# The second attention of a four-layer model, rebuilt on 63 token coordinates and a row of ones, in 64x64 tiles

## What was changed

`CD` drops the last coordinate (which is minus the sum of the others) from every weight matrix, on the weight side. The row that comes free in the tokens (`XZ`) holds ones. Once, in the last image of the Nystrom attention, W_q W_k^T is made (`MM`), and with it the keys, values and queries' weights for 63 coordinates (`W2`, `WQ`). Per image, a query-side operand (`PR`) of 64 rows is made per head: 63 rows of -2 M x, and a last row with the squared norm of the query; the scores of a head are then one product over 64 rows, straight from the tokens. Two heads lie on the two halves of the rows, and every product is four 64x64 tiles (row half by column half). Keys are still made, for their norms alone, which VectorE now sums. The split into high and low parts is gone, all weights are plain fp32. The clamp writes into the tile in which the exponential is taken. The sum of the two accumulators and the residual are done by VectorE and GpSimd, the last image's by VectorE and ScalarE. The ring of score tiles goes from 4 units of one head to 3 units of two heads. The diff, cut to its core (the functions of before that it replaces stand above):

```diff
+    for o in (0, D):
+c[o:o + D - 1, C_DROP:C_DROP + D - 1] = np.eye(D - 1)
+c[o + D - 1, C_DROP:C_DROP + D - 1] = -1.0
...
-WH = sb("WH", [128, Y_W], F32R)
-WL = sb("WL", [128, Y_W], F32R)
+CD = sb("CD", [128, D])
+WV = sb("WV", [128, H * D])
+WQ = sb("WQ", [128, H * D])
+W2 = sb("W2", [128, 2, H, D])
...
+        def weights_turned():
+            pe.wait_ge(sem("cd"), 1)
+            for w in range(2):
+                for p in range(H // 2):
+                    c = (w * (H // 2) + p) * 128
+                    last = nc.tensor.matmul(PS[:, TAIL + 1, c // 2:c // 2 + D], MQ[0:D, c:c + 128], CD[0:D, :],
+                                            start=True, stop=True)
+            last.then_inc(sem("w_mm"), 1)
+        def weights_dropped(k, bank, src):
+            pe.wait_ge(sem("w_kept"), k)
+            if k == 1:
+                pe.wait_ge(sem("f_res"), upto(B - 2, 3, 3))
+            for half in HALVES:
+                last = nc.tensor.matmul(PS[half, bank, :], CD[half, :], src[half, :], start=True, stop=True)
+            last.then_inc(sem("w_mm"), 1)
+        def weights_paired():
+            pe.wait_ge(sem("w_kept"), 4)
+            for p in range(H // 2):
+                for half in HALVES:
+                    last = nc.tensor.matmul(PS[half, TAIL + 1, p * D:(p + 1) * D], WR_[half, 0, p, :], WR_[half, 1, p, :],
+                                            start=True, stop=True)
+            last.then_inc(sem("w_mm"), 1)
+        NORM = {1: (centred,), 5: (spreads,), 6: (weights_turned,),
+                7: (router, lambda: weights_dropped(1, TAIL, MQ[:, H * D:2 * H * D])),
+                8: (lambda: weights_dropped(2, TAIL + 1, WV),), 9: (lambda: weights_dropped(3, TAIL, MQ[:, 0:H * D]),),
+                10: (scales, weights_paired)}
...
+        def weights_kept(k):
+            act.wait_ge(sem("w_mm"), k + 1)
+            if k == 4:
+                last = nc.scalar.mul(MM[:, :], PS[:, TAIL + 1, 0:H // 2 * D], -2.0)
+            else:
+                dst = (WR_[:, :, :, :].rearrange("p w h d -> p (w h d)"), W2[:, 0, :, :].rearrange("p h d -> p (h d)"),
+                       W2[:, 1, :, :].rearrange("p h d -> p (h d)"), WQ[:, :])[k]
+                last = nc.scalar.copy(dst, PS[:, TAIL + 1 - k % 2, :])
+            last.then_inc(sem("w_kept"), 1)
+        NORM.update({2: (squared,), 6: (lambda: rooted(EARLY, NORMS),), 7: (lambda: weights_kept(0),),
+                     8: (lambda: weights_kept(1),), 9: (widths, lambda: weights_kept(2)),
+                     10: (lambda: weights_kept(3),), 11: (lambda: weights_kept(4),)})
...
-RING = 4
+RING = 3
...
+UNITS = 5
+LAST = UNITS - 1
+ACC, MADE = (0, 7), 5
+PIECES = {0: ((None, "query0"), ("weigh", "pairs0")), 1: ((None, "query1"), ("weigh", "pairs1")),
+          2: ((None, "keys"), ("weigh", None)), 3: ((None, "values"), ("weigh", None)), 4: ((None, "rest"), ("weigh", None))}
+diagonal = [(r, c) for r in range(2) for c in range(2)]
...
+        def spread_out(b):
+            i, o = divmod(b, 2)
+            x = XM[HALVES[o], i, :]
+            for k, half in enumerate(HALVES):
+                nc.gpsimd.tensor_copy(XZ[k * D:k * D + D - 1, b, 0:N], x[0:D - 1, 0:N]).then_inc(sem("d_xa"), 1)
+                pool.wait_ge(sem("d_xa"), 2 * b + k + 1)
+            nc.gpsimd.tensor_copy(ZT[:, b, 32:64], XZ[:, b, 256:288]).then_inc(sem("d_x"), 1)
+            pool.wait_ge(sem("d_x"), b + 1)
+        def residual(b):
+            i, o = divmod(b, 2)
+            mine, own, other = HT[HALVES[o], i, 0:N], HALVES[o], HALVES[1 - o]
+            need(pool, ("d_acc", b + 1))
+            nc.gpsimd.tensor_tensor(mine, RS[own, :], mine, ALU.add).then_inc(sem("d_own"), 1)
+            pool.wait_ge(sem("d_own"), b + 1)
+            nc.gpsimd.tensor_copy(RU[own, :], RS[other, :]).then_inc(sem("d_turn"), 1)
+            pool.wait_ge(sem("d_turn"), b + 1)
+            nc.gpsimd.tensor_tensor(mine, RU[own, :], mine, ALU.add).then_inc(sem("d_res"), 1)
...
+        def query(n, s):
+            if s == 0:
+                need(pe, ("d_x", n + 1), ("d_vr", n), ("d_ls", n))
+            else:
+                need(pe, ("d_pr", 2 * n + 1))
+            for r, c in diagonal:
+                w = (4 * r + 2 * s + c) * D
+                last = nc.tensor.matmul(PS[HALVES[c], MADE + r, 0:NP], WQ[HALVES[r], w:w + D], XZ[HALVES[r], n, 0:NP],
+        def pairs(n, s):
+            need(pe, ("d_sq", 2 * n + s + 1))
+            for r, c in diagonal:
+                w = (2 * c + s) * D
+                nc.tensor.matmul(PS[HALVES[c], MADE + r, 0:NP], MM[HALVES[r], w:w + D], XZ[HALVES[r], n, 0:NP],
+                                 start=True, stop=False, skip_group_check=True)
+            for r, c in diagonal:
+                last = nc.tensor.matmul(PS[HALVES[c], MADE + r, 0:NP], CO[HALVES[r], C_LAST:C_LAST + D], SQ[HALVES[r], s, c, :],
+                                        start=False, stop=True, skip_group_check=True)
+            last.then_inc(sem("d_p"), 1)
+        def by_token(n, k):
+            need(pe, ("d_ks", n + 1) if k else ("d_pr", 2 * n + 2))
+            for r, c in diagonal:
+                g = (2 * r + c) * D
+                last = nc.tensor.matmul(PS[HALVES[c], MADE + r, :], XZ[HALVES[r], n, g:g + D],
+                                        W2[HALVES[r], k, :, :].rearrange("p h d -> p (h d)"), start=True, stop=True)
+            last.then_inc(sem("d_v" if k else "d_k"), 1)
+        def rest(n):
+            need(pe, ("d_vm", n + 1))
+            for j in range(2):
+                for c in range(2):
+                    last = nc.tensor.matmul(PS[HALVES[c], MADE, 0:4 * D].rearrange("p (k t d) -> p k t d", k=2, t=2),
+                                            ZT[HALVES[c], n, 32 - 32 * j:96 - 32 * j], W2[HALVES[c], :, 2 * c + j:H:4, :],
+                                            start=j == 0, stop=j == 1, skip_group_check=True)
+            last.then_inc(sem("d_l"), 1)
+        def scores(b, m):
+            if m == 0:
+                need(pe, ("d_pr", 2 * b + 2))
+            for t in range(2 if m < LAST else 1):
+                need(pe, ("d_cl", clamps(b, m - 1) + 2 * t + 2 if m else 18 * b - (2 if t else 0)))
+                if m < LAST:
+                    for r, c in diagonal:
+                        g = (2 * t + c) * D
+                        last = nc.tensor.matmul(PS[HALVES[c], 1 + 2 * t + r, 0:NP], XZ[HALVES[r], b, g:g + D],
+                                                PR[HALVES[r], b % 2, m, :], start=True, stop=True)
+        def weigh(b, m):
+            if m == 0:
+                need(pe, ("d_vm", b + 1), ("d_acc", b))
+            if m == LAST:
+                need(pe, ("d_vr", b + 1))
+            n = slot(b, m)
+            for k in range(2 if m < LAST else 1):
+                need(pe, ("d_e", 10 * b + 2 * m + (k + 1 if m < LAST else 2)))
+                h = (m + 4 * k) * D
+                for r, t in diagonal:
+                    last = nc.tensor.matmul(PS[HALVES[t], ACC[r], 0:NP],
+                                            VM[HALVES[r], b % 2, t, h:h + D] if m < LAST else VR[HALVES[r], b % 2, t, :],
+                                            EX[HALVES[r], n, k, t, :], start=m == k == 0, stop=m == LAST,
+                                            skip_group_check=True)
...
+        def body(b):
+            for m in range(UNITS):
+                if m < LAST:
+                    scores(b, m + 1)
+                elif b + 1 < B:
+                    scores(b + 1, 0)
+                for what, name in PIECES[m]:
+                    if what:
+                        weigh(b, m)
+                    if name and b + 1 < B:
+                        piece(b + 1, name)
+        for name in ("query0", "pairs0", "query1", "pairs1", "keys"):
+            piece(0, name)
+        scores(0, 0)
+        piece(0, "values")
+        piece(0, "rest")
+        for b in range(B):
+            body(b)
+        spin(4, MADE)
...
+        def squared(n, s):
+            need(act, ("d_q", 2 * n + s + 1), ("d_p", 2 * n + s - 1))
+            nc.scalar.activation(SQ[:, s, :, :], PS[:, MADE:MADE + 2, 0:NP], ACT.Square).then_inc(sem("d_sq"), 1)
+        def keys(n):
+            need(act, ("d_k", n + 1), ("d_k2", n))
+            nc.scalar.activation(KQ[:, :].rearrange("p (t n) -> p t n", t=2), PS[:, MADE:MADE + 2, :], ACT.Square
+                                 ).then_inc(sem("d_ks"), 1)
+        def values(n):
+            need(act, ("d_v", n + 1), ("d_pv", UNITS * (n - 1)))
+            nc.scalar.copy(VM[:, n % 2, :, :], PS[:, MADE:MADE + 2, :]).then_inc(sem("d_vm"), 1)
+        def rest(n):
+            need(act, ("d_l", n + 1), ("d_lk", n), ("d_pv", UNITS * (n - 1)))
+            nc.scalar.activation(LS[:, :], PS[:, MADE, 0:2 * D], ACT.Square).then_inc(sem("d_ls"), 1)
+            nc.scalar.copy(VR[:, n % 2, :, :], PS[:, MADE, 2 * D:4 * D].rearrange("p (t d) -> p t d", t=2)
+                           ).then_inc(sem("d_vr"), 1)
```

(104 more changed lines are left out.)

300 lines of the change are left out of this document (66 added, 234 removed).

## The computation

```python
def _L1_attn_ref(x, e, p, ln_scale, W_q, W_k, W_v, W_o, gamma):
    xn = _ln(x, ln_scale)                    # 8 x 269 x 64
    Q = jnp.einsum('bse,hef->bhsf', xn, W_q) # 8 heads of 64
    K = jnp.einsum('bse,hef->bhsf', xn, W_k)
    V = jnp.einsum('bse,hef->bhsf', xn, W_v)
    q2 = jnp.sum(Q * Q, axis=-1)[..., :, None]
    k2 = jnp.sum(K * K, axis=-1)[..., None, :]
    qk = jnp.einsum('bhsf,bhtf->bhst', Q, K)
    sqdist = jnp.maximum(q2 + k2 - 2.0 * qk, 0.0)
    scores = jnp.exp(-gamma * sqdist)
    out = jnp.einsum('bhst,bhtf->bhsf', scores, V)
    return out.transpose(0, 2, 1, 3).reshape(B, S, H * E) @ W_o.T
...
h = h + _L1_attn_ref(_layernorm(h, axis=-1), ...)
```

## Where the time went without the edit

| | |
|---|---|
| time before, median of 3 runs | 698.52 us (698.47 to 699.04) |
| the profiled execution | 698.84 us |
| its span | 697.0 us |
| TensorE matmul busy | 654.9 us (94%) |
| TensorE weight load busy | 510.2 us (73%) |
| VectorE busy | 407.8 us (59%) |
| ScalarE busy | 373.5 us (54%) |
| GpSimd busy | 230.4 us (33%) |
| mean granted TensorE clock | 0.974 |
| first score product of the second attention, start | 466.1 us |
| last group of score products, start | 620.0 us |

### One profiled run, no edit

One profiled execution on the slowest core, in us unless ns is written; L12 is line 12 of the kernel. 1 busy time (PEld: TensorE's weight loads), 2 busy tenths in 40 slices (PEclk: granted clock), 3 DMA queues, 4 the chain that ended last, 5 costly groups with the idle time before them and its releaser, 6 DMA issues. The chain is left out here.

```text
span 697.0 us, 16424 instructions
## 1 busy us (share of the span) xinstructions
PE 654.9 (94%) x6665; PEld 510.2 (73%) x6665; DVE 407.8 (59%) x832; ACT 373.5 (54%) x1032; POOL 230.4 (33%) x205
## 2 busy tenths in 40 slices
PE   9988999999999999999989999699999999999895
PEld 5777888898989898989847665476666666657555
DVE  2557475858575858575643333247777777754331
ACT  4666585747474656555246555135655454546431
POOL 4065444444453536354310451033232222201001
PEclk9999999999999999999999999859999999998999
DMA  8200000000000000000000000000000000000000
GB/s 288 98 1 2 2 1 2 2 2 2 1 2 1 2 2 1 2 3 1 1 2 2 3 2 2 0 1 2 1 1 1 0 1 1 1 1 1 1 17 17
DMA packets 5219, 8.31 MB, mean 12 GB/s; under 512 B 3608, under 2 KB 4120, under 8 KB 4760
## 3 DMA queue, kind: packets, MB, share of 16 engines
q1 hardware_dynamic: 4552, 7.20, 3.2%
q10 hardware_dynamic: 592, 0.07, 0.1%
HBM read 6.71 MB, written 0.55 MB: 10 GB/s over the span
## 5 line engine op out<-in xcount | busy, mean ns | idle before, releaser
L1334 POOL TENSOR_TENSOR STD<-STD,NN 91x492 f32<-91x492 f32 (+1 forms) x96 | 104.2, 1100 | 147.2 <-DVE NN L1487 80.8
L1487 DVE SCALAR_TENSOR_TENSOR NN<-ST,PS 91x492 f32<-91x492 f32 x96 | 62.8, 660 | 54.5 <-PE PS L942 54.2
L942 PE MATMUL PS<-ST 128*91 128x123 f32 x768 | 92.6, 271 | 1.9 <-DVE ST L1496 1.8
L942 PE MATMUL PS<-NN 128*91 128x123 f32 (+1 forms) x768 | 89.8, 267 | 2.1 <-DVE NN L1487 2.1
L942 PEld LDWEIGHTS PS<-ST 128*91 128x91 f32 x768 | 83.5, 159 | 7.3 <-DVE ST L1496 2.7
L942 PEld LDWEIGHTS PS<-NN 128*91 128x91 f32 x768 | 81.1, 159 | 10.2 <-DVE NN L1487 6.6
L2014 PE MATMUL PS<-QR,KA 128*128 128x270 f32 x256 | 72.3, 413 | 0.0
L1496 DVE SCALAR_TENSOR_TENSOR ST<-PS,STD 91x492 f32<-91x492 f32 (+1 forms) x96 | 56.5, 599 | 26.4 <-POOL STD L1334 18.5
L2130 DVE TENSOR_SCALAR CL<-PS,K 128x270 f32<-128x270 f32 x144 | 65.6, 495 | 10.2 <-PE PS L2014 4.5
L1213 ACT ACTIVATE STD<-ST 91x492 f32<-91x492 f32 (+1 forms) x96 | 51.0, 569 | 33.5 <-DVE ST L1496 33.5
L2071 ACT ACTIVATE EX<-CL,NG 128x540 f32<-128x540 f32 x64 | 46.7, 741 | 33.1 <-DVE CL L2130 33.1
(11 more groups left out here) (354 smaller groups left out, 1214.0 us busy)
## 6 DMA issues: line engine op xcount, KB each, us to landing
TP<-taps SPq DMA_DIRECT2D x1, 1204.0 KB, 15.0
MA<-mat SPq DMA_DIRECT2D x1, 1120.0 KB, 7.2
MF<-mat SPq DMA_DIRECT2D x1, 1024.0 KB, 11.8
WI<-wide SPq DMA_DIRECT2D x1, 902.0 KB, 8.7
CO<-const SPq DMA_DIRECT2D x1, 512.0 KB, 14.9
MQ<-mat SPq DMA_DIRECT2D x1, 512.0 KB, 15.4
out<-OS SPq DMA_DIRECT2D x8, 45.0 KB
XA<-xpatch SPq DMA_DIRECT2D x1, 256.0 KB, 3.1
```

The source lines that it names most:

```text
L942: last = nc.tensor.matmul(PS[0:NL, PINV + q, h % 4 * SW + c0:(h % 4 + 1) * SW], x[:, h, 0:NL], x[:, h, c0:SW], start=True, stop=True)
L1334: nc.gpsimd.tensor_tensor(TD[:, 4 * q:4 * q + 4, c0:SW], SA[:, 4 * q:4 * q + 4, c0:SW], NN[0:NL, 4 * q:4 * q + 4, c0:SW], ALU.subtract).th ...
L1487: v.scalar_tensor_tensor(out=NN[0:NL, own, :], in0=ST[0:NL, b % 2, own, :], scalar=N_S, in1=heads4(PS[0:NL, PINV + q, 0:4 * SW]), op0=ALU. ...
```

## On the chip

Run time went down by 4.6%.

| | before | after |
|---|---|---|
| time, median | 698.78 us (4 executions, 698.47 to 702.54) | 669.38 us (4 executions, 661.58 to 670.62) |
| ratio after / before | | 0.9544 (95% interval 0.9463 to 0.9625) |
| span of the profiled execution | 697.0 us | 668.8 us |
| TensorE matmul busy | 654.9 us | 626.2 us |
| VectorE / ScalarE / GpSimd busy | 407.8 / 373.5 / 230.4 us | 376.9 / 367.4 / 200.5 us |

What follows compares the result with a forecast made beforehand. TensorE was taken to bound the second attention (18.46 of 19 us busy). Its images gain 34 us; prologue 5, weights 5 and residual 1.5 are given back, net 23 less: 675 us, 8 times in 10 between 662 and 688.

Steps and rivals of the forecast that it cites:

- the stretch from first score product to last: Second attention, eight images: seven periods of 15.6 us and the last image take 120 instead of 154 us, 34 less.
- the weights made once: Products making the new weights once cost 5 us, where TensorE has no gaps to hide them.
- the prologue: Start of second attention, at clock 0.50: more TensorE waits raise the clock later, costing about 5 us with first values.
- the residual: End of the second attention: adding the residual through GpSimd or ScalarE costs 1.5 us.
- Two heads on 64 rows halve the score products: Second attention: two heads side by side turn 16 score products a period into 8, about 4.4 us less.
- The norm products go: Second attention: the norm products are dropped, with 16 weight loads of 0.15 us a period.
- A period of 15.6 us: Second attention, per image: 14.0 us of TensorE work (25 sets 11.4, keys and values 1.75, rest 0.85) plus waits.
- a last image of 10.5: Second attention: the last image, without projections, takes about 10.5 us instead of 14.5.
- VectorE stays below TensorE: Second attention: VectorE gets 8.3 us of clamps and 4 us of copies and sums, so it does not limit.
- The strongest other way: Projections' two banks change hands six times a period; about 1 us open each gives period 21.5, kernel near 712 us.
- the forecast's own losses: Time given back against the 34 us gain: prologue about 5 us, weights made once 5, residual 1.5.

Runs made afterwards that it cites:

- another kernel with the same fill: Changed kernel with sums moved behind the last unit's clamps and useless products in TensorE's waits, prologue to final products; 664.50 us, ratio 0.9484 to the kernel before.

## Afterwards

### Why the prediction was right

The main cause of the outcome is a shorter period of the second attention, at which TensorE works nearly all the time before (18.46 of 19 us) and after (14.84 of 15): it fell from 20.37 to 14.80 us in each of six steady periods, and from 12.55 to 9.63 us for the last image. The kernel as a whole gained 28.2 us between the two profiled spans and 29.4 us between the medians (698.78 and 669.38). Where the 5.6 us of a period come from can be read off TensorE's products, each counted from its start to the start of the next one, over one steady period of each profiled trace (from 530.99 us before, from 519.57 after; a wait counts with the product ahead of it):

| TensorE's products in one period | before, us | after, us |
|---|---|---|
| scores of the full units | 7.57 | 4.21 |
| scores of the last rows | 1.03 | 0.91 |
| norm products | 1.60 | none |
| projections (after: with the query-side operand) | 5.40 | 5.42 |
| weighing of the values | 4.85 | 4.25 |
| sum | 20.4 | 14.8 |

So the scores give 3.4 us, the norms 1.6 and the weighing 0.6; the projections, without the split into high and low parts but with the new operand, cost the same as before.

The forecast was 675 us with a gain of 22.5 by its own terms (called 23). Term by term, forecast and measured: the stretch from first score product to last gains 34, measured 38.9; the weights made once cost 5, measured 4.9; the prologue costs 5, measured a gain of 1.7; the residual costs 1.5, measured 0.8. Not forecast at all: the first mixture is 0.9 us shorter, and the last mixture, whose code did not change, 7.6 us longer. That adds up to the 28.2 us. Direction and main mechanism were right. The nearness of the sum is partly luck: without the last mixture's 7.6 us, which are the clock's, it would have come out at about 662, the lower end of the range, and two of the ten executions of the changed kernel, those with the highest mean clock (0.978), took 661.09 and 661.58 us, just under the forecast's 662.

- **Two heads on 64 rows halve the score products, 8 sets fewer an image, about 4.4 us.** Right in kind, too large in size. The 0.56 us of a product, from which the 4.4 was worked out, is busy time with the tail behind it; from start to start it is 0.47 (7.57 / 16), and the scores gave 3.4 us. Doing the 8 sets (a set is four 64x64 products side by side) twice in the changed kernel raised its period by 2.92 us, against 3.64 of pure work (8 x 0.455). Fewer rows alone gave nothing: the old kernel's score products over 64 rows instead of 128 made its period 0.8 us longer. It is the second head beside the first that pays.
- **The norm products go, 16 loads of 0.15 us.** They are gone, with 1.6 us of TensorE's period. Alone they are worth about half of that: with 12 of the 16 left out in the old kernel, its period fell by 0.89 us, 0.07 us each, and part of the rest came back as longer waits of TensorE for ScalarE's squares.
- **What the forecast left out: one tile shape throughout.** With only the weighing put back into 128x64 tiles, streaming the same columns, the changed kernel's period rose by 1.04 us, to 15.84; the weight loads stand 0.39 us or more idle at each of the ten changes of shape. The weighing then took 4.85 us of the period again, as in the old kernel, where it took 4.25 in one shape; the rest of the 1.04 fell on what stands beside it. In the old kernel's period ten such changes stood around its weighing too, and the changed kernel has none. The Trainium skill, TensorEngine Tiling (Array Packing), section Key Properties, says that changing the tiling mode, unlike changing the tile, drains TensorE; this case's traces agree, with loads that stand idle for mostly 0.35 to 0.41 us at such a change and 1.04 us a period from one kind of product.
- **A period of 15.6 us, from 14.0 of sets and 1.6 of waits, and a last image of 10.5.** Measured 14.80 and 9.63. The work was nearly right, 13.7 us (25 sets of 0.455, 1.77 for keys and values, and 0.56 instead of 0.85 for the rest); the waits were 1.1, not 1.6. This made the gain up to the last scores too small: 34 us forecast, and 154.1 went to 115.2, which is 38.9. The split of the time before was wrong too: dividing 154 us by eight gave 19.25 where the steady period is 20.37, and the last image took 12.55, not 14.5. That did not enter the sum, which took the 154 us whole.
- **VectorE stays below TensorE.** True for its busy time (11.3 of 15 us), not in every place. Doing its 1.22 us sum of squared keys twice raised the period by 1.12 us, since the sum stands ahead of clamps that the next image's scores wait for; moved behind them, the period fell from 14.80 to 14.54.
- **The strongest other way, 1 us open at each of six hand-overs, period 21.5.** It did not come: the waits of TensorE's weight loads at these hand-overs are 0.3 to 0.65 us, and the products themselves wait 0.17 us a period, since other products stand in between. (With the forecast's own losses of 11.5 us such a period gives about 717 us, not the 712 that it stated.)
- **The prologue costs 5 us more, by a clock that rises later.** Wrong: the clock rose at 470.2 us before and 470.9 after, though the stage began 4 us later, and the prologue, from its first copy to the first score product, got 1.7 us shorter (14.3 to 12.6). With the first image's values and rest it is 4.2 us shorter, up to the first emptying of the accumulator (38.4 to 34.2). Its price is there in both: with products of zeros in TensorE's waits the clock stayed at 1.00 in one execution and the stretch up to the first score product took 9.5 us; in another kernel with the same fill it was at 0.50 for 3.4 us and the stretch took 10.9.
- **The weights made once cost 5 us.** Right: left out, the first mixture starts at 358.8 instead of 363.8 us, with one fall of the clock of 3.4 us ahead of it in either. The residual's price at the end was put at 1.5 us and is 0.8 (from the last emptying of the accumulator to the next stage, 1.9 us before and 2.7 after).
- **What nobody forecast: the last mixture, unchanged in code, took 77.7 us instead of 70.1.** That is the clock. It is at 0.50 for 23.8 us of it, against 6.8. Over the profiled executions of all kernels that have no added products in this stage, its length follows that number alone, whatever was done in front of it:

| us at 0.50 in the last mixture | its length, us | kernel |
|---|---|---|
| 6.8 | 70.1 | before |
| 6.8 | 69.8 | before, few norm products |
| 6.8 | 69.9 | after, no weights' products |
| 10.2 | 71.5 | after, scores twice |
| 10.2 | 71.4 | after, weighing in 128x64 tiles |
| 13.6 | 73.2 | after, another execution |
| 13.6 | 73.1 | after, prologue filled |
| 23.8 | 77.7 | after |
| 23.8 | 77.8 | after, sums twice |
| 23.8 | 77.9 | before, scores over 64 rows |
| 27.2 | 79.4 | after, sums later |

Each microsecond at the lower level costs 0.46 us ((77.8 - 70.0) / 17). The old kernel can fall into it as well (77.9 us), so this is no fixed cost of the change. Repeated, the changed kernel took 661.1 to 668.3 us, in the order of its mean clock (0.978 to 0.964). Whether the changed kernel draws the long form more often than the old one, and why, stays open. One thing in front of the stage did change: TensorE stands idle there for 1.66 us instead of 0.78, behind the longer residual. But kernels with this longer wait had 6.8 us at the lower level as well as 27.2, so it alone does not decide.

### What to carry to other kernels

Where TensorE bounds a stage and heads have 64 channels, put two side by side on the rows rather than pad the contraction, and give all products of the stage one tile shape: here the halved scores were worth 3.4 us, the norm products that went with them up to 1.6, and the single shape about 1 us, of a 20.4 us period. Price a product by the time from its start to the next one's start, not by its busy time, which counts the tail. Read the period of a pipelined stage from one recurring instruction, not from the stage's length divided by its turns. Before crediting or blaming a change for time in a stage that it doesn't touch, put the stage's length against its time at the lower clock.

### What the runs showed of the hardware

- At most changes of tile shape the weight loads stand idle for 0.35 to 0.41 us even where no semaphore holds them (0.16 at one change from 128 rows to 64). TensorE's products lose less, about 0.1 us a change: the cost to the period was 1.04 us for the ten changes around the weighing groups of one image, and 0.8 us where scores had another shape than the projections around them.
- Over 64 rows a record of 270 columns takes as long as over 128, 0.227 us from start to start; four products in 64x64 tiles take together what one 128x128 product takes, 0.455 us.
- The clock can fall in a stretch in which TensorE has no gap. In the last norm the weight loads are busy all the time (5.00 of 5 us) with products of 2, 8 or 90 columns, and the clock fell at 597.2 us, in the midst of it, though there had been a gap of 1.66 us ahead of it (up to 591.1). With 14 products of 512 columns put in, the clock fell all the same, at 592.4 us and for 10.2 us; TensorE's last gap of more than 0.25 us, one of 0.8 us, had ended at 584.7. In the prologue, where TensorE waited between products of 270 columns, 0.7 to 2.6 us at a time, fillers kept it at 1.00 in one execution and left 3.4 us at 0.50 in another. The Trainium skill, TensorE: Matmul & The Clock Gate, section HAM oscillation, tells to keep TensorE free of long idle gaps; the prologue agrees (20.5 us at 0.50 unfilled, none and 3.4 filled), and the last norm shows that this is not enough.
- At the same order of instructions the falls come at different places from execution to execution: the changed kernel spread over 9.5 us (661.1 to 670.6), and its times follow the mean clock (0.978 to 0.962).
